# Half-size corner products in a blocked triangular inverse, and five VectorE steps regrouped or moved, in a delta-attention and expert kernel

### What is the reference?

```python
def short_conv(x, w):                       # causal, 4 taps, per channel
    xp = pad(x, 3 rows in front)
    return silu(sum(xp[:, i:i + T] * w[:, i] for i in range(4)))

q, k, v = (short_conv(x @ W, w) for W, w in ...)          # 16 heads of 128
gk   = -exp(A_log) * softplus(x @ f_w1 @ f_w2 + dt_bias)   # per channel
beta = sigmoid(x @ b_w)
q, k = l2norm(q) * 128 ** -0.5, l2norm(k)
for t in range(T):                                         # per batch and head
    S = S * exp(gk_t)[:, None]
    S = S + beta_t * outer(k_t, v_t - k_t @ S)
    o_t = q_t @ S
o = rms(o) * o_norm_w * sigmoid(x @ g_w1 @ g_w2 + g_b2)
x = layernorm(x + o.reshape(T, 16 * 128) @ o_w)
x = layernorm(x + top2_of_16_experts(x) + shared_expert(x))
# x: (4, 1024, 256) float32
```

### Which lines change?

- Levels 5 and 6 of the inverse, and of the products of L: only the corner that is used is multiplied. At level 6 one 64 x 64 corner per chunk, at level 5 two 32 x 32 corners (`corners`).
- Convolution, half F: the 3 halo columns got one VectorE step per tap. Now GpSimd multiplies the shifted tails by the 3 tap weights (`halo_mul`), VectorE sums them (`tensor_reduce`) and adds the product of the next tap for all 3 columns.
- The log1p remainder (`f_low`): its addition of 1 goes to ScalarE (`f_w`), and the rest becomes one VectorE step.
- The rounding of a head's weights (`w_top`) goes from VectorE to ScalarE.
- The order of the operations in all engines' lists is another, in the loop over heads and in the last pass.

```diff
+        def corners():
+            return [(slice(HALF * j, HALF * j + HALF // 2), slice(HALF * j + HALF // 2, HALF * (j + 1))) for j in range(2)]
...
             @of_head(0)
+            def halo_mul(n, x):                                   # GpSimd
+                if x == QF:
+                    pool.wait_ge(tail_q, n + 1)
+                else:
+                    pool.wait_ge(tap_done, cv(n, {KF: KL, VF: VL}[x]))
+                wait(pool, conv_done, cv(n - 1, x))
...
+                moved = bass.AP(moved.tensor, moved.offset, [moved.ap[0], [1, HALO], [1, HALO]])
+                nc.gpsimd.tensor_tensor(hprod[:, at], moved, bcast(convw[:, at, n, 0:HALO].unsqueeze(2), [P, HALO, HALO]), ALU.mult
+                                        ).then_inc(halo_prod, 1)
...
-                nc.gpsimd.tensor_tensor(fsp[:, 3], fsp[:, 3], fsp[:, 0], ALU.add).then_inc(f_add, 1)
+                nc.gpsimd.tensor_tensor(fsp[:, 3], fsp[:, 0], fsp[:, 3], ALU.subtract).then_inc(f_add, 1)
...
+            def w_top(m):                                         # ScalarE, was VectorE's tensor_copy
...
+                nc.scalar.copy(whh[:, m % 2], wh[:]).then_inc(w_high, 1)
...
+            def f_w(n, s):                                        # ScalarE
+                act.wait_ge(f_exp, half(n, s))
+                wait(act, d_done, half(n, s) - 1)
+                nc.scalar.activation(fsp[:, 3], fsp[:, 1], ACT.Identity, bias=1.0).then_inc(f_w1, 1)
...
                     end = back == HALO                            # VectorE, conv
-                    if s == F:
-                        if back > 1:
-                            dve.wait_ge(halo_step, HALO * (3 * n + (QF, KF, VF).index(x)) + back - 1)
-                        nc.vector.scalar_tensor_tensor(dst[:, 0:back], tail[:, at, HALO - back:], w, dst[:, 0:back],
+                    if s == F and back == 1:
+                        done = 3 * n + (QF, KF, VF).index(x)
+                        dve.wait_ge(halo_prod, done + 1)
+                        nc.vector.tensor_reduce(halo[:, at], hprod[:, at].rearrange("p i j -> p j i"), mybir.AxisListType.X, ALU.add
+                                                ).then_inc(halo_step, 1)
+                        dve.wait_ge(halo_step, 2 * done + 1)
+                        nc.vector.scalar_tensor_tensor(dst[:, 0:HALO], src[:, 0:HALO], convw[:, at, n, HALO:TAPS], halo[:, at],
                                                        ALU.mult, ALU.add).then_inc(halo_step, 1)
+                        dve.wait_ge(halo_step, 2 * done + 2)
...
-                nc.vector.tensor_scalar(fsp[:, 3], fsp[:, 1], 1.0, 1.0, ALU.add, ALU.subtract).then_inc(f_w1, 1)
                 dve.wait_ge(f_w1, half(n, s))
-                nc.vector.tensor_tensor(fsp[:, 3], fsp[:, 1], fsp[:, 3], ALU.subtract).then_inc(f_sub, 1)
+                nc.vector.scalar_tensor_tensor(fsp[:, 3], fsp[:, 3], 1.0, fsp[:, 1], ALU.subtract, ALU.subtract).then_inc(f_sub, 1)
...
+                    if l == LOW:                                  # VectorE, add_t
+                        ins = nc.vector.tensor_tensor(left, left, blocked(narrow(TI[s]), n), ALU.add)
+                    else:
+                        for j, (own, other) in enumerate(corners()):
+                            at = slice(HALF // 2 * j, HALF // 2 * (j + 1))
+                            ins = nc.vector.tensor_tensor(TM[other, s, :, own], TM[other, s, :, own], narrow(TI[s])[other, :, at], ALU.add)
...
+                if s == L and l == LEVELS - 1:                    # TensorE, level
+                    for b in range(C):
+                        ins = mm(quad(LV[L])[0:HALF, b, HALF:], KR[:, h % 2, L, b, 0:HALF], decayed(h, L)[:, 0, b, HALF:])
+                elif s == L and l == LEVELS - 2:
+                    for b in range(C):
+                        for own, other in corners():
+                            ins = mm(quad(LV[L])[own, b, other], KR[:, h % 2, L, b, own], decayed(h, L)[:, 0, b, other])
...
-                    ins = mm(quad(TI[s])[:, b], NT[:, s, l - LOW, b], TM[:, s, b])
+                    if l == LOW:                                  # TensorE, x_
+                        ins = mm(quad(TI[s])[:, b], NT[:, s, l - LOW, b], TM[:, s, b])
+                    elif l == LEVELS - 2:
+                        for own, other in corners():
+                            ins = mm(quad(TI[s])[other, b, own], NT[own, s, l - LOW, b, other], TM[own, s, b, own])
+                    else:
+                        ins = mm(quad(TI[s])[HALF:, b, 0:HALF], NT[0:HALF, s, l - LOW, b, HALF:], TM[0:HALF, s, b, 0:HALF])
...
-                        ins = mm(narrow(TI[s])[:, b], TT[:, h % 2, s, b], XL[:, s, b])
+                        if l == LOW:                              # TensorE, t_
+                            ins = mm(narrow(TI[s])[:, b], TT[:, h % 2, s, b], XL[:, s, b])
+                        else:
+                            for j, (own, other) in enumerate(corners()):
+                                at = slice(HALF // 2 * j, HALF // 2 * (j + 1))
+                                ins = mm(narrow(TI[s])[other, b, at], TT[other, h % 2, s, b, other], XL[other, s, b, at])
...
-                        ins = mm(narrow(TI[s])[0:HALF, b], XL[:, s, b], right[:, b])
+                        ins = mm(narrow(TI[s])[0:HALF, b], XL[HALF:, s, b], right[HALF:, b])
```

More of the change, by code:

```diff
@@ L116, in build @@
         pre = sb("pre", [P, 2, TH])
-        tail = sb("tail", [P, 3, HALO])
+        tail = sb("tail", [P, 3, 2 * HALO])
+        hprod = sb("hprod", [P, 3, HALO, HALO])
+        halo = sb("halo", [P, 3, HALO])
         sq = sb("sq", [P, C, P])
@@ L703, in _ @@
                 m, n, o = h + 2, h + 1, h - 2
+                level(0, h, F)
+                halo_mul(n, QF)
+                pair_blocks(1, h, L)
+                pair_blocks(1, h, F)
                 level(0, h, L)
-                pair_blocks(1, h, F)
-                pair_blocks(1, h, L)
-                level(0, h, F)
+                pair_blocks(2, h, F)
                 level(1, h, F)
-                pair_blocks(2, h, F)
+                halo_mul(n, KF)
+                softplus_a(n, L)
@@ L710, in _ @@
+                softplus_b(n, L)
                 pair_blocks(2, h, L)
                 level(1, h, L)
+                pair_blocks(3, h, F)
                 level(2, h, F)
+                level(2, h, L)
+                level(3, h, F)
                 pair_blocks(3, h, L)
[L714 to L717, removed]
+                level(3, h, L)
+                softplus_a(n, F)
+                halo_mul(n, VF)
@@ L718, in _ @@
+                pair_blocks(4, h, L)
+                softplus_b(n, F)
+                pair_blocks(5, h, L)
+                q_times_k(n)
+                pair_blocks(6, h, L)
+                level(4, h, L)
+                level(4, h, F)
                 pair_blocks(4, h, F)
-                level(3, h, F)
-                level(3, h, L)
+                inv_rms(o)
+                level(5, h, F)
                 pair_blocks(5, h, F)
-                pair_blocks(4, h, L)
-                softplus_a(n, F)
@@ L724, in _ @@
-                level(4, h, F)
-                pair_blocks(6, h, F)
[L726 to L738, removed]
+                w_rest(m)
@@ L739, in _ @@
+                level(5, h, L)
+                level(6, h, F)
+                level(6, h, L)
+                init(n, L)
+                columns(n)
+                pair_blocks(6, h, F)
                 init(n, F)
+            pair_blocks(1, H - 1, F)
             level(0, H - 1, L)
             level(0, H - 1, F)
+            pair_blocks(2, H - 1, F)
             z_clear(H - 1)
+            pair_blocks(1, H - 1, L)
+            pair_blocks(3, H - 1, F)
+            pair_blocks(4, H - 1, F)
@@ L744, in _ @@
+            pair_blocks(5, H - 1, F)
             level(1, H - 1, L)
+            pair_blocks(6, H - 1, F)
             level(1, H - 1, F)
-            pair_blocks(1, H - 1, F)
-            pair_blocks(2, H - 1, F)
-            pair_blocks(1, H - 1, L)
             pair_blocks(2, H - 1, L)
+            pair_blocks(3, H - 1, L)
+            pair_blocks(4, H - 1, L)
+            pair_blocks(5, H - 1, L)
             level(2, H - 1, L)
-            pair_blocks(3, H - 1, L)
             level(2, H - 1, F)
+            level(3, H - 1, L)
@@ L753, in _ @@
+            level(4, H - 1, L)
             level(3, H - 1, F)
-            pair_blocks(4, H - 1, L)
-            level(3, H - 1, L)
-            pair_blocks(3, H - 1, F)
             level(4, H - 1, F)
[L758 to L761, removed]
             pair_blocks(6, H - 1, L)
             inv_rms(H - 3)
+            level(5, H - 1, L)
+            level(6, H - 1, L)
             level(5, H - 1, F)
-            pair_blocks(5, H - 1, F)
@@ L796, in _ @@
             act.wait_ge(s_act, 3)
+            @of_head(0)
+            def w_top(m):
+                act.wait_ge(w_loaded, 16 * (m + 1))
```

(204 more changed lines are left out.)

322 lines of the change are left out of this document (155 added, 167 removed).

### What does the profiler show before the change?

One profiled execution on the slowest core, in us unless ns is written; L12 is line 12 of the kernel. 1 busy time (PEld: TensorE's weight loads), 2 busy tenths in 40 slices (PEclk: granted clock), 3 DMA queues, 4 the chain that ended last, 5 costly groups with the idle time before them and its releaser, 6 DMA issues.

```text
span 1075.7 us, 20822 instructions; the slowest of 8 cores (1053.8 to 1075.7 us)
## 1 busy us (share of the span) xinstructions
PE 960.1 (89%) x6752; PEld 856.7 (80%) x6752; DVE 804.7 (75%) x1918; ACT 593.7 (55%) x1340; POOL 737.0 (69%) x999
## 2 busy tenths in 40 slices
PE   5475797989999999999999999999999999997995
PEld 3364686979787978898989898989888989996884
DVE  5548385878778787878787878786979686444998
ACT  2846374657566666666656566666666662123330
POOL 4387576777767877787878787878787877423341
PEclk9688798999999999999999999999999999998998
DMA  3101504030312112121212121212121211031110
GB/s 115 51 17 27 60 24 64 22 70 21 41 42 54 40 24 60 36 56 35 58 34 60 32 61 35 58 32 61 30 64 29 45 26 48 2 110 58 59 30 20
DMA packets 121370, 48.75 MB, mean 45 GB/s; under 512 B 65456, under 2 KB 116656, under 8 KB 121264
## 3 DMA queue, kind: packets, MB, share of 16 engines
q1 hardware_dynamic: 121264, 47.42, 19.6%
HBM read 35.94 MB, written 11.46 MB: 44 GB/s over the span
## 4 chain that ended last, share of the span: by engine, by line
PE 58%; DVE 23%; issue 9%; DMA 5%; ACT 3%; POOL 1%; SPq 0%; DVEq 0%; POOLq 0%; ACTq 0%
PE a L1790 17%; PE ch L1790 11%; PE tiF L1790 7%; PE lvL L1790 6%; PE lvF L1790 6%; PE tiL L1790 5%; DVE pre L1169 5%; DVE pre L1167 3%; DVE NTK L1239 3%; DMA TT<-scr_TT 2%; PE a L1883 2%; DMA scr_T<-bT 1%; DVE TT L1212 1%; DVE tiF L1380 1%; DVE acc L1458 1%
## 5 line engine op out<-in xcount | busy, mean ns | idle before, releaser
L670 POOL TENSOR_TENSOR NTK<-NTK,PB 128x256 f32<-128x256 f32 x192 | 125.7, 655 | 127.3 <-issue 72.6
L1169 DVE SCALAR_TENSOR_TENSOR pre<-a,const,pre 128x511 f32<-128x511 f32 (+2 forms) x240 | 175.5, 736 | 2.1 <-ACT pre L826 1.4
L1790 PE MATMUL lvF<-FF,NTK 128*128 128x128 f32 x896 | 122.4, 280 | 6.3 <-POOL FF L673 3.5
L1790 PE MATMUL lvL<-FL,NTK 128*128 128x128 f32 x896 | 120.0, 277 | 4.4 <-POOL FL L673 2.3
L1790 PEld LDWEIGHTS lvF<-FF,NTK 128*128 128x128 f32 x896 | 114.7, 195 | 10.4 <-POOL FF L673 4.2
L1790 PEld LDWEIGHTS lvL<-FL,NTK 128*128 128x128 f32 x896 | 110.1, 194 | 5.8 <-POOL FL L673 3.0
L673 POOL TENSOR_TENSOR FF<-FF,PB 128x512 f32<-128x512 f32 x96 | 107.8, 1123 | 0.0
L1167 DVE SCALAR_TENSOR_TENSOR pre<-tail,const,pre 128x1 f32<-128x1 f32 x144 | 91.2, 633 | 14.8 <-ACT pre L826 14.0
L1790 PE MATMUL a<-xh,whh 128*128 128x512 f32 (+1 forms) x192 | 80.4, 419 | 9.7 <-DVE pre L1169 9.4
L962 ACT COPY U<-ch 128x128 f32<-128x128 f32 x120 | 31.9, 266 | 97.3 <-PE ch L1790 96.7
L1790 PE MATMUL a<-xh,whl 128*128 128x512 f32 (+1 forms) x192 | 73.7, 384 | 0.0
(11 more groups left out here) (373 smaller groups left out, 2845.9 us busy)
## 6 DMA issues: line engine op xcount, KB each, us to landing
wh<-in_heads SPq DMA_DIRECT2D x16, 512.0 KB, 7.6
scr_A<-NTK SPq DMA_DIRECT2D x30, 256.0 KB, 2.3
TM<-scr_T SPq DMA_DIRECT2D x15, 512.0 KB, 4.1
TT<-scr_TT SPq DMA_DIRECT2D x15, 512.0 KB, 5.5
fsp<-in_experts SPq DMA_DIRECT2D x6, 384.0 KB, 3.4
ow<-in_o_w SPq DMA_DIRECT2D x16, 128.0 KB, 3.8
wh<-in_experts SPq DMA_DIRECT2D x3, 384.0 KB, 3.2
R<-in_xT SPq DMA_DIRECT2D x2, 512.0 KB, 8.0
```

What stands on the lines that cost most here:

```text
L670: nc.gpsimd.tensor_tensor(kl, kl, bcast(pl[:, :, 1:2], [P, C * HALF // n, n]), ALU.mult)
L1169: nc.vector.scalar_tensor_tensor(dst[:, back:], src[:, 0:TH - back], w, dst[:, back:], ALU.mult, ALU.add).then_inc(conv_done if end else c ...
L1790: return nc.tensor.matmul(o, l, r, start=start, stop=stop)
```

### How fast was the old version?

| | |
|---|---|
| time, median of 3 runs | 1086.82 us (1080.04 to 1089.67) |
| profiled execution: time / span of its slowest core | 1077.97 us / 1075.7 us |
| spans of the 8 cores | 1053.8 to 1075.7 us |
| PE busy | 960.1 us, 89% |
| DVE busy | 804.7 us, 75% |
| POOL busy | 737.0 us, 69% |
| ACT busy | 593.7 us, 55% |
| chain that ended last, by engine | PE 58%, DVE 23%, issue 9%, DMA 5%, ACT 3%, POOL 1% |

### What was expected?

TensorE was taken to set the pace in steady heads, with VectorE on the path around the convolutions. TensorE's net 0.5 us plus 1.2 us of stalls, 1.7 us x 15 heads, took 25 us off 1087: 1060 us, between 1030 and 1088.

### Faster or slower?

The kernel now needs 3.6% less time.

| | before | after |
|---|---|---|
| time, median | 1086.92 us (1080.04 to 1089.67) | 1049.92 us (1039.71 to 1056.22) |
| ratio, 95% interval | 1 | 0.9637 [0.9539, 0.9736] |
| the same comparison on another chip | 1077.65 us | 1039.17 us: 0.9617 [0.9571, 0.9664] |

A forecast was written before the change was run, and what follows sets the result against it.

The forecast's parts named there:

- the cost of level 5: TensorE, level 5: five sets become twice as many 32-column instructions at an estimated 59 ns, about 0.3 us more per head.
- Level 6: TensorE, level 6: three sets per head go from 0.89 to 0.61 us with 64 columns, 0.84 us less.
- The relief of VectorE: VectorE: regrouped halo, moved log1p step and weight rounding, less split additions: some 4.7 us of 43 less per head.
- The new halo: VectorE, three convolutions: one small sum and one three-column step each, about 2.4 us per head against 5.8.
- What that relief was to bring: Steady heads: of about 4 us of TensorE stalls per head, VectorE's gain with the new order removes 1.2 us.
- The way to the other side: Level 5 products stay at 76 ns, 5 x 0.33 us more; moved links delay convolutions 1 us; about 1110 us; slower: 0.10.

### Why was the prediction right in its direction, and where its sum failed?

The prediction said 1060 us, 25 to 27 us less, between 1030 and 1088. Measured were 1049.92 us and a ratio of 0.9637, 37 us less: the direction and the range held, and a third of the gain was missing from the sum. Several of its terms came out otherwise, and one came near by luck.

**The main cause.** The gain comes from two limits relieved together, shorter products on TensorE and fewer steps on VectorE, in a new order of the lists: 2.3 to 2.5% for the pair on top of the order, where one alone gives 0.2 and the other 0.3 to 0.6%. Before, TensorE was occupied for 51.3 of 53.9 us of a head, and VectorE held 23% of the chain. With the corner products put alone into the old kernel the time was 0.4% longer, not shorter: TensorE's busy time per head fell from 51.3 to 49.8 us at the full clock, and its share of the chain went from 58 to 49% while VectorE's rose from 23 to 27%. With the new order and corners, but the old VectorE steps, the best head took 53.3 us, as with the order alone, and VectorE's share of the chain was 25% instead of 13. With the new order and VectorE steps, but full products, it took 52.4 us, with 72% of the chain on TensorE. Only with both did it come to 50.5 us. In ratios: the order alone gives 0.987; corners on top of it 0.9847 and the VectorE steps on top of it 0.981 to 0.984, which is hardly more; all together 0.9617 to 0.9637. These ratios have intervals of 0.5 to 1% to either side; the best heads, 53.3, 53.3, 52.4 and 50.5 us, say the same. Whether the pair would give as much in the old order was not measured.

**The step that failed: the cost of level 5.** The prediction took its price for 32 columns, 59 ns an instruction, from a straight line through 128 and 64 columns, so that the five sets of a head would cost 0.3 us more than before. A set takes 0.37 us, 23 ns an instruction. Five sets take 1.9 us where three of 0.89 and two of 0.84 took 4.35: 2.5 us less instead of 0.3 more. The Trainium skill, "TensorEngine Tiling (Array Packing)", section Key Properties, says that different tiles of the array load weights and multiply in parallel, and the two corners of a chunk lie in different tiles; the 23 ns would fit with that, but no run here separates the overlap from a small cost of each instruction.

**Level 6 was right:** 0.60 us was measured for a set, where 0.61 was taken, and 0.84 us was to be saved per head in three sets. The sum left out one thing: the first full set behind a narrow one takes 0.15 to 0.2 us more, and a head has nine of these where it had two. The row with this price, 1.09 us, stands in the kernel before right behind the 0.61 that the prediction read. In the best heads TensorE's busy time is 50.7 us with full products and 48.4 with corners: 2.3 us net, where 0.5 was forecast; the two levels alone would give 3.3. TensorE idles 0.5 us more in such a head, and so the best head gets 1.8 us shorter (52.4 to 50.5). The mean head of core 3 gets 0.9 us shorter.

**The relief of VectorE came near in size, by luck, and was worth more than its share of the sum.** Forecast were 4.7 us per head less for the regrouped and moved steps, measured 4.2 for the whole change (43.9 to 39.7). But the new order alone already took 1.7 off (43.8 to 42.1 in the mean of all cores from the seventh head on): the halo steps, still in their old form, cost 3.5 us per head there instead of 5.7 (core 3). On top of the order the steps took 2.9 (to 39.2), and the corner products gave 0.5 back (to 39.7): a split addition takes 2 x 0.29 us, 0.57 where one of 0.41 stood, twice a head. The new halo takes 1.2 us, where 2.4 was taken.

**What that relief was to bring came out in size only.** The prediction counted 1.2 us per head, out of "about 4 us" of TensorE's stalls; its own row, 95.31 us busy of 100, leaves 2.5 us in a head of 53.9. With full products, order and steps together bring 1.65 to 1.9%, 18 to 20 us, 1.2 to 1.4 per head. But of the idle time only 0.7 us per head went away (2.6 to 1.9 in the mean of all cores from the seventh head on); TensorE's busy time fell by 1.3 us (52.0 to 50.7), with the same products, in part since the clock no longer fell. What the sum had no room for is that VectorE's relief is also the condition under which TensorE's saving arrives at all. Adding the parts, each priced alone, also failed: corners +0.4% and the rest -1.65 to -1.9% do not add up to -3.6 to -3.8%.

**The way to the other side did not happen.** It said that small products do not get below 76 ns and that the links moved to GpSimd and ScalarE delay the convolutions. Those of level 5 take 23 ns, and with the new order, the moved steps and full products the kernel was 1.65 to 1.9% faster than before.

**The clock had a part.** Of the 72 heads of all cores from the seventh on, 43 had a granted clock of about 0.97 before and took 54.9 us in the median, the others 1.00 and 53.9. With the new order alone 66 of the 72 had the full clock, 53.4 us in the median; with corners alone 57 had a lower one, and at 0.94 a head took 56.0 us. So some 0.6 us per head of the order's gain (43/72 of the 1.0 between the two medians, an estimate) is the clock that no longer falls, besides 0.5 us of the order at the full clock. In the whole change 8 of 72 heads had a lower clock and took 55.5 us in the median, with full products none: a part of what the corners save goes there. The prediction read a granted clock of 1.00 in one stretch of one core and left it there.

**What stays open.** The slowest core of a profiled execution holds several heads of 55 to 66 us, in all these kernels, most of them early, and no run shows why. And why the median head of after lies 1.2 us above its best is not settled: taking away the transfers of the low levels' products to DRAM changed neither the best head nor the measured time. The trip of the solved blocks through DRAM was in all kernels, and its part is open.

### What carries over to other kernels?

Where one engine fills a period and another holds a quarter of the chain, price a change by the pair: here shortening only the first moved the path to the second, with nearly the same period. Do the two cuts together before you judge either; on top of the order, shorter products gave 0.2%, fewer VectorE steps 0.3 to 0.6%, and both 2.3 to 2.5%. Read the price of a narrow product from a row of that very shape, not by extending a line between two larger ones, and add what the next full set pays.

### What did the runs show of the hardware that was not expected?

- Sixteen float32 instructions with 32 stationary and 32 moving columns take 0.37 us on the chain. With all 128 rows instead of 32 it is nearly the same: the set of level 5 of L starts at 629.29, the next work at 629.67, 24 ns an instruction. Timeline of TensorE, core 3 after (start us, us):

```profile
629.29 0.45 PE L1839 MATMUL lvL<-FL,NTK 128*32 128x32 f32 x16
629.67 1.05 PE L1839 MATMUL a<-ones,fsp 128*128 128x1 f32 x8
630.58 0.47 PE L1839 MATMUL ch<-U,KRt 128*128 128x128 f32 x2
```

  The row below it shows the contrary: one moving column, but 128 stationary ones, takes 0.91 us for 8, 114 ns each. In these rows the stationary columns set the price of a small product: 23 to 24 ns for 32, 75 for 64 (level 6, 0.60 us for 8), and 105 to 114 for 128, whether 1, 64 or 128 columns move. The Trainium skill, "TensorE: Matmul & The Clock Gate", section LDWEIGHTS (loading the stationary operand), says that a load's time goes by its columns and not by the contraction; these rows agree. The Trainium skill's "TensorE: Matmul & The Clock Gate", section Wait — 56ns, not 53.3ns?, has start to start never below about 25 ns; 23 ns was measured here, and the measurement decides.
- A return from narrow to full products costs 0.15 to 0.2 us of TensorE (1.09 for 0.89 us, 0.59 for 0.44, 0.42 for 0.22). The Trainium skill's "TensorEngine Tiling (Array Packing)", section Key Properties, says that changing the tiling mode drains the engine; the rows fit with that.
- The granted clock fell to 0.60 right after 2.5 us in which TensorE was busy for 1.51 (kernel before), and that head took 1.1 us longer than the one before it.
- The same VectorE step on three columns took 834 ns in the kernel before and, read on core 3, 256 ns with the new order of the lists alone and 210 ns with the new order and the corner products; its form and its data were unchanged. No run shows what lengthened it. The new form, which adds a ready sum, takes 221 ns, so that regrouping did not make this step cheaper; it left fewer of them.
